# A graph attention kernel: one-hots built behind the scalings, edge lists reloaded by GpSimd

**Trace summary.** How to read it: one execution, slowest core, us unless ns; L and a number is a source line. 1 busy time by engine, 2 the same in 40 slices (tenths; PEclk the granted TensorE clock), 3 DMA queues, 4 the chain that set the end, 5 groups by cost and what they waited for, 6 DMA issues and landing times. The chain is left out here.

```text
span 6550.3 us, 103912 instructions
## 1 busy us (share of the span) xinstructions
PE 4910.4 (75%) x19579; PEld 2517.9 (38%) x19579; DVE 2990.7 (46%) x8434; ACT 1524.3 (23%) x5108; POOL 4516.2 (69%) x4746
## 2 busy tenths in 40 slices
PE   6677777777777776788888888887777777777776
PEld 5333333333333335444444444443333333333333
DVE  5655555555555557333333333333444444444444
ACT  3222222222222224111111111111222222222222
POOL 1466666666666655777777777776777777777775
PEclk8788787887878885888888888888888888888888
DMA  8444444444444436444444444443444444444443
GB/s 202 125 120 119 120 119 119 119 120 120 119 119 119 120 101 204 125 124 124 125 124 125 125 125 125 125 125 104 127 131 131 131 131 131 131 130 130 131 131 108
DMA packets 502804, 832.58 MB, mean 127 GB/s; under 512 B 172680, under 2 KB 343101, under 8 KB 502749
## 3 DMA queue, kind: packets, MB, share of 16 engines
q0 software_dynamic: 225712, 624.70, 33.7%
q1 hardware_dynamic: 232619, 168.31, 9.0%
q10 hardware_dynamic: 44418, 38.94, 1.9%
HBM read 773.37 MB, written 58.13 MB: 127 GB/s over the span
## 5 line engine op out<-in xcount | busy, mean ns | idle before, releaser
L694 POOL DMA_INDIRECT work<-table,idx x4689 | 4441.6, 947 | 1825.9 <-issue 1277.6
L1044 PE MATMUL wide<-work,hots 128*64 128x256 f32 (+1 forms) x9378 | 3077.9, 486 | 1199.5 <-DMA work<-table,idx 558.4
L1044 PEld LDWEIGHTS wide<-work,hots 128*64 128x64 f32 x9378 | 1488.0, 170 | 2488.4 <-issue 1995.9
L1652 DVE TENSOR_TENSOR sums<-sums,wide 128x128 f32 x782 | 225.5, 288 | 2046.8 <-PE wide L1060 1915.7
L790 ACT ACTIVATE group_sums<-wide 64x256 f32<-64x256 f32 (+1 forms) x1173 | 444.6, 379 | 1926.4 <-PE wide L1049 1915.2
L1049 PE MATMUL wide<-heads 64*64 64x256 f32 (+1 forms) x2346 | 870.5, 456 | 0.0
L1639 DVE TENSOR_SCALAR hots<-wide,rel_cols,heads 128x64 f32<-128x64 f32 x3126 | 811.2, 334 | 93.8 <-DVE sums L1652 89.8
L1060 PE MATMUL wide<-ident,group_sums 64*128 64x64 f32 x2346 | 381.0, 242 | 182.6 <-ACT group_sums L790 158.4
L1049 PEld LDWEIGHTS wide<-heads 64*64 64x64 f32 x2346 | 250.1, 149 | 606.4 <-issue 606.4
L1473 DVE TENSOR_TENSOR work<-work,wide 128x1024 f32<-128x1024 f32 x391 | 465.4, 1218 | 8.6 <-ACT wide L816 0.5
L789 ACT ACTIVATE heads<-wide 64x1 f32 (+1 forms) x391 | 63.6, 163 | 1560.2 <-PE wide L1049 1560.2
(11 more groups left out here) (193 smaller groups left out, 2724.1 us busy)
## 6 DMA issues: line engine op xcount, KB each, us to landing
heads<-table SPq DMA_DIRECT2D x1173, 64.0 KB
work<-table,idx POOLq DMA_INDIRECT x4689
heads<-rel_flat SPq DMA_DIRECT2D x130, 192.0 KB
table<-work SPq DMA_DIRECT2D x48, 264.0 KB, 2.2
table<-heads ACTq DMA_DIRECT2D x129, 96.0 KB
heads<-table SPq DMA_DIRECT2D x129, 96.0 KB, 2.6
out<-heads ACTq DMA_DIRECT2D x129, 96.0 KB
work<-in_x SPq DMA_DIRECT2D x48, 256.0 KB, 2.9
```

The costliest lines, as they stand in the source:

```text
L694: pool.indirect_dma_start(gathered(blk.slot, widths[r])[0:blk.rows, c, 0:row_widths[r]], None, tables[r], bass.IndirectOffsetOnAxis(ap=idx ...
L1044: mm = pe.matmul(banks[2 + half][0:WINDOW, 0:widths[r]], hot[blk.slot][0:rows, c * WINDOW:(c + 1) * WINDOW], gathered(blk.slot, widths[r]) ...
L1652: dve.tensor_tensor(win, win, new, ALU.add).then_inc(R[r]["added"], 1)
```

**Old kernel.**

| | before |
|---|---|
| median of 3 runs | 6561.34 us (6559.62 to 6565.71) |
| the profiled execution's own time | 6552.14 us, span 6550.3 us |
| mean granted TensorE clock | 0.818 |
| PE busy | 4910.4 us (75%) |
| DVE busy | 2990.7 us (46%) |
| ACT busy | 1524.3 us (23%) |
| POOL busy | 4516.2 us (69%), 4441.6 us of it in 4689 indirect gathers of 947 ns |

**Reference program.**

```python
# round 0: attention
h = jnp.einsum('ni,hio->hno', x, W)
edge_attn = leaky_relu(attn_src[:, src] + attn_dst[:, dst], 0.2)
edge_attn_exp = exp(edge_attn - max(edge_attn))
attn_sum = segment_sum(edge_attn_exp.T, dst, N)
out = segment_sum((edge_attn_exp / (attn_sum[dst].T + 1e-10))[..., None] * h[:, src], dst, N)
x = layernorm(x + (out + x))
# rounds 1 and 2: GCN, each followed by leaky and one more product
agg = segment_sum(w[:, None] * h[src], dst, N) + b
...
x = layernorm(x + leaky(concat([x, root2]) @ Wl + bl))
```

**Modification.** In the attention round, VectorE builds `hotT` of the next block where it built both, multiplies the rows by the probabilities, adds the last group of the block before, and builds `hot` of the next block last. In the first stage GpSimd reads the packed lists back (each row of the tile one contiguous piece of 13 x 128 edges), destinations and sources ahead of the weights; the edge lists are loaded ahead of the node features; the start of each group's window is spread at batch 45 of the table; the columns are turned two at a time through four banks; those of the weights are turned, stored, and the sums cleared, after the test that chooses between the windowed and the plain path.

```diff
-    RELOAD_AT, STORE_REL_AT = 32, FULL_TILES // T0 + 1
+    BASE_AT = 45
     PARTS0 = [(0, 28), (28, 44), (44, FULL_TILES // T0 + 2)]
-    STORE_PARTS_AT = [34, 47]
+    STORE_PARTS_AT = [40, 49]
...
+        w_stage, fv_stage = src_f, dst_f
...
-            def load_rows():
-
-                sp.wait_ge(scattered, 16 * 8)
-                sp.wait_ge(rows_zero, ROWS_ZERO)
-                sp.wait_ge(w0_ok, 1)
-                for rows, flat in ((dst_rows, flat_d), (src_rows, flat_s), (w_rows, flat_w), (fv_rows, flat_fv)):
-                    r3 = rows.rearrange("p (k e) -> p k e", k=ROWT)
-                    sp.dma_start(r3[:, 0:FT, :], flat[0:FT * P * P, :].rearrange("(k p e) o -> p k (e o)", p=P, e=P)).then_inc(rows_in, 16)
...
-            for bt in FIRST[0:2]:
-                load_x(bt)
             sp.wait_ge(rows_zero, RUNS_ZERO)
-            sp.wait_ge(w0_in, 16 * KB)
-            sp.wait_ge(a_in, 32)
             load_runs(run_d, dst, run_in)
             load_runs(run_s, src, run_in)
-            for bt in FIRST[2:X0]:
+            for bt in FIRST[0:X0]:
                 load_x(bt)
             load_runs(run_w, edge_weight, run_in)
             for bt in FIRST:
...
-                if bt.b == RELOAD_AT:
-                    load_rows()
-                if bt.b == STORE_REL_AT:
-                    sp.wait_ge(rows_f, 3)
-                    sp.dma_start(rel_flat.rearrange("(k p e) -> p k e", p=P, e=P), rel16.rearrange("p (k e) -> p k e", k=ROWT)).then_inc(w_saved, 16)
                 if bt.b in STORE_PARTS_AT:
                     store_part(STORE_PARTS_AT.index(bt.b))
+            sp.wait_ge(rows_f, 3)
+            sp.dma_start(rel_flat.rearrange("(p f) -> p f", p=P), rel16).then_inc(w_saved, 16)
             store_part(len(PARTS0) - 1)
 
-            sp.wait_ge(cols_done, 4 * ROWT)
-            sp.dma_start(w_cols, w_rows).then_inc(w_saved, 16)
-            sp.dma_start(fv_cols, fv_rows).then_inc(w_saved, 16)
+            sp.wait_ge(cols_done, COLS2)
+            sp.dma_start(w_cols, w_stage).then_inc(w_saved, 16)
+            sp.dma_start(fv_cols, fv_stage).then_inc(w_saved, 16)
...
-            def scatter_runs(half):
+            def scatter(half, done, *pairs):
 
                 at = slice(half * HALF, (half + 1) * HALF)
-                pool.wait_ge(packing, PLACED)
-                if half:
-                    pool.wait_ge(scattered, 16 * 4)
-                for flat, run in ((flat_d, run_d), (flat_s, run_s), (flat_w, run_w), (flat_fv, run_fv)):
+                for flat, run in pairs:
                     pool.indirect_dma_start(flat, bass.IndirectOffsetOnAxis(ap=run_off[half][:, 0:1], axis=0),
-                                            run[at, 0:RUN], None).then_inc(scattered, 16)
-
-            pool.wait_ge(consts_ok, N_CONSTS)
-            scatter_runs(0)
-            scatter_runs(1)
+                                            run[at, 0:RUN], None).then_inc(done, 16)
+
+            def load_rows(done, *pairs):
+
+                whole = FULL_ROWS * CPAD
+                for flat, rows in pairs:
+                    pool.dma_start(rows[0:FULL_ROWS, :], flat[0:whole, :].rearrange("(p e) o -> p (e o)", e=CPAD)).then_inc(done, 16)
+                    pool.dma_start(rows[FULL_ROWS:FULL_ROWS + 1, 0:KEPT - whole],
+                                   flat[whole:KEPT, :].rearrange("(p e) o -> p (e o)", p=1)).then_inc(done, 16)
+
+            edges, weights = ((flat_d, run_d), (flat_s, run_s)), ((flat_w, run_w), (flat_fv, run_fv))
+            pool.wait_ge(packing, PLACED)
+            scatter(0, scattered, *edges)
+            pool.wait_ge(scattered, 16 * 2)
+            scatter(1, scattered, *edges)
+            scatter(0, w_scattered, *weights)
+            pool.wait_ge(scattered, 16 * 4)
+            pool.wait_ge(rows_zero, ROWS_ZERO)
+            load_rows(rows_in, (flat_d, dst_rows), (flat_s, src_rows))
+            step = GROUP * P
+            pool.dma_start(base_raw[0:1, 0:GROUPS - 1], flat_d[0:(GROUPS - 1) * step, :].rearrange("(g e) o -> o g e", e=step)[:, :, 0],
+                           allow_slow_non_contiguous=True).then_inc(rows_in, 16)
+            pool.dma_start(base_raw[0:1, GROUPS - 1:GROUPS],
+                           flat_d[(GROUPS - 1) * step:(GROUPS - 1) * step + 1, :]).then_inc(rows_in, 16)
+            pool.wait_ge(w_scattered, 16 * 2)
+            scatter(1, w_scattered, *weights)
+            pool.wait_ge(w_scattered, 16 * 4)
+            load_rows(w_rows_in, (flat_w, w_rows), (flat_fv, fv_rows))
...
-            act.wait_ge(cols_done, 4 * ROWT)
             act.wait_ge(consts_ok, N_CONSTS)
-            act.activation(iota_p, iota_f[:, :], ACT.Copy).then_inc(iota_ok, 1)
+            act.wait_ge(packing, PLACED + 6)
+            act.wait_ge(scattered, 16 * 4)
+            act.wait_ge(w_scattered, 16 * 4)
+            act.activation(sums[:, 0:4 * RW], zero_win[:, 0:1].broadcast_to((P, 4 * RW)), ACT.Copy).then_inc(sums_zero, 1)
+            act.wait_ge(cols_done, COLS1)
+
+            def write_iota():
+                act.wait_ge(cols_done, COLS2)
+                act.activation(iota_p, iota_f[:, :], ACT.Copy).then_inc(iota_ok, 1)
...
-            def turn_cols(k):
-                at_least(pe, cols_done, 4 * (k - 1))
-                for j, rows in enumerate((dst_f, src_f, w_rows, fv_rows)):
-                    pe.transpose(banks[6 + k % 2][:, j * P:(j + 1) * P], rows[:, k * P:(k + 1) * P], ident[:, :]).then_inc(cols_turned, 1)
+            def turn_cols(first, pair, *tiles):
+
+                for i, k in enumerate(range(2 * pair, min(2 * pair + 2, ROWT))):
+                    for j, rows in enumerate(tiles):
+                        at = (i * 2 + j) * P
+                        mm = pe.transpose(banks[pair % 4][:, at:at + P], rows[:, k * P:(k + 1) * P], ident[:, :])
+                mm.then_inc(cols_turned, 1)
 
             for bt in FIRST:
                 mm_x(bt)
                 if bt.b + 2 < len(FIRST):
                     turn_x(FIRST[bt.b + 2])
-
-            pe.wait_ge(consts_ok, N_CONSTS)
-            pe.wait_ge(base_done, 3)
-            for k in range(ROWT):
-                mm = pe.matmul(banks[7][:, k:k + 1], base_wide[0:1, k * P:(k + 1) * P], ones[0:1, 0:1], start=True, stop=True)
-            mm.then_inc(base_mm, 1)
-            pe.wait_ge(rows_f, 2)
-            for k in range(ROWT):
-                turn_cols(k)
+                if bt.b == BASE_AT:
+
+                    pe.wait_ge(consts_ok, N_CONSTS)
+                    pe.wait_ge(base_done, 3)
+                    for k in range(ROWT):
+                        mm = pe.matmul(banks[7][:, k:k + 1], base_wide[0:1, :].rearrange("o (p k) -> o k p", k=ROWT)[:, k, :],
+                                       ones[0:1, 0:1], start=True, stop=True)
+                    mm.then_inc(base_mm, 1)
 
             pe.wait_ge(p0_row, len(FIRST))
             pe.wait_ge(base_done, 6)
             for j, row in enumerate((self_from, self_to)):
                 pe.matmul(banks[4 + j][:, 0:GROUPS], ones[0:1, :], row[0:1, :], start=True, stop=True).then_inc(base_mm, 1)
+            pe.wait_ge(rows_f, 2)
+            for pair in range(COLS1 // 2):
+                at_least(pe, cols_done, 2 * (pair - 3))
+                turn_cols(0, pair, dst_f, src_f)
 
             pe.wait_ge(span_step, 7)
             for j in (0, 1):
-                pe.transpose(banks[2][0:1, j * P:(j + 1) * P], worst[:, j:j + 1], ident[:, :]).then_inc(span_turned, 1)
-            pe.wait_ge(cols_done, 4 * ROWT)
+                pe.transpose(banks[6][0:1, j * P:(j + 1) * P], worst[:, j:j + 1], ident[:, :]).then_inc(span_turned, 1)
+            pe.wait_ge(w_rows_in, 16 * 4)
+            for pair in range(COLS1 // 2):
+                pe.wait_ge(cols_done, COLS1 + 2 * max(0, pair - 3))
+                turn_cols(1, pair, w_rows, fv_rows)
+            pe.wait_ge(cols_done, COLS2)
...
+            dve.wait_ge(w0_ok, 1)
+            for rows, pad in ((dst_rows, 2 * N), (src_rows, 0), (w_rows, 0.0), (fv_rows, 0.0)):
+                dve.memset(rows[P - 32:P, :], pad).then_inc(rows_zero, 1)
...
-            dve.wait_ge(scattered, 16 * 8)
-            dve.memset(sums[:, 0:RUNS_END], 0.0).then_inc(sums_zero, 1)
-
-            split_part(1)
-
-            dve.wait_ge(rows_in, 16 * N_ROW_DMAS)
+            dve.memset(sums[:, 4 * RW:RUNS_END], 0.0).then_inc(sums_zero, 1)
+
+            dve.wait_ge(rows_in, 16 * 6)
...
+            split_part(1)
             dve.wait_ge(base_mm, 1)
...
-            for k in range(ROWT):
-                dve.wait_ge(cols_turned, 4 * k + 4)
-                bank = banks[6 + k % 2]
-                for j, cols in enumerate((rel_cols, idx_cols, w_rows, fv_rows)):
-                    dve.tensor_copy(cols[:, k * P:(k + 1) * P], bank[:, j * P:(j + 1) * P]).then_inc(cols_done, 1)
             split_part(2)
+
+            def copy_cols(first, *tiles):
+
+                for pair in range(COLS1 // 2):
```

(68 more changed lines are left out.)

**Estimate beforehand.** The prediction took GpSimd to bound the attention round at 15.0 to 15.2 us a block. From 6561 us it took 245 us for the round and 30 us for the first stage, giving 6286 us, range 6240 to 6385 us.

**Effect.** The edit saved 3.0% of the run time.

| | before | after |
|---|---|---|
| median, us | 6560.48 (6557.83 to 6565.71, 4 runs) | 6362.81 (6358.26 to 6369.46, 4 runs) |
| profiled execution: time, span, us | 6552.14, 6550.3 | 6362.52, 6360.6 |
| mean granted TensorE clock | 0.818 | 0.827 |
| PE / DVE / POOL busy, us | 4910.4 / 2990.7 / 4516.2 | 4772.2 / 2985.5 / 4544.1 |
| block pitch in the attention round, us | 17.07 | 15.47 |

The ratio is 0.9699, with a 95% interval of 0.9682 to 0.9715: 3.0% faster, inside the forecast range and 77 us above the forecast. The pitch is the mean distance between the starts of two score additions (L1447 before, L1477 after) from 600 to 2000 us.

A forecast was written before the change was run, and what follows sets the result against it.

The forecast's parts named there:

- What held the round, and that the reordering frees it: Attention round: one-hots ahead of the first scaling leave TensorE idle 3.24 us a block; with only `hotT` ahead, that goes.
- `hot` moved behind the last addition costs nothing: Attention round, VectorE: the 0.95 us of `hot` moves behind the last addition, under TensorE's sum of the second group.
- GpSimd alone bounds the round at 15.0 to 15.2 us a block: Attention round: GpSimd, needing 15.03 us for 12 gathers, sets the block time after the change, 2.0 us less a block.
- TensorE's chain: Attention round: TensorE's work for a block falls from about 17.04 to 13.8 us once 3.24 us of idling goes.
- The gain forecast for the round, 245 us: Attention round: 2.0 us less in some 130 blocks is 260 us, with 15 us allowed for remaining waits.
- The first stage gives 30 us: First stage: 30 us gained, estimated from VectorE's idle 8.72 us and the 93.43 us in which GpSimd waits.
- the sync queue's wait: First stage: without the sync queue waiting for the scatters and issuing the reload, the table should end sooner; no separate size.
- VectorE's idle 8.72 us: First stage, before the first gather: VectorE idles 8.72 us for a product TensorE makes only behind the last batch; counted towards 30 us.
- The strongest case for a slower kernel: Attention round: `hotT`'s load or another release holds the scalings, `hot` adds 0.95 us a block: 6655 us; chance of slower 0.03.

**Why the prediction was right, and what it mis-sized.**

- **What held the round, and that the reordering frees it: right, and this is the main cause.** The prediction said that VectorE's two one-hots, the first of which waits for the sum that still reads the old one, stand ahead of the scalings and leave TensorE idle for 3.24 us a block, so that it frees GpSimd's buffer late. With only this order changed, on the old first stage, the kernel took 6341.7 us against 6556.0 us, 214 us less, which is the whole gain of 3.0%. The block pitch (from one block's scores to the next) fell from 17.07 to 15.43 us, and TensorE's idle time ahead of the first sum was gone. The pitch fell by half of the 3.24 us only, since GpSimd then sets most of it: TensorE now idles elsewhere, 2.1 us a block for the top scores and 1.4 us for the maximum. With only the old order put back, the pitch was 17.07 us again and the kernel 9 us slower than before.
- **`hot` moved behind the last addition costs nothing: right.** In the changed kernel it takes 0.95 us without a wait in every block, and VectorE then still waits 2.4 us in the mean (1.75 us at least) for the gathers before it can score.
- **GpSimd alone bounds the round at 15.0 to 15.2 us a block: mis-sized.** The pitch of the changed kernel is 15.47 us, 0.4 us a block above GpSimd's own pace. The prediction took TensorE's chain for 17.04 - 3.24 = 13.8 us and so below GpSimd's 15.03 us, and it added GpSimd's work and TensorE's as if they only overlapped. They are also linked in a loop: GpSimd may refill a block's third group only when TensorE has summed the third group of two blocks before, TensorE does so only behind the next block's maximum, and that needs the gathers just issued. The parts are four gathers of the third group (4.71 us), their landing (1.95 us), scores and maximum (3.36 us), the sum of the last group (4.54 us) and GpSimd's start (0.93 us). The loop holds GpSimd in about half of the blocks: the first gather of the third group is late in 48 of 90, and no other gather is. Three changes to the changed kernel (6362.8 us) bear on it. With the maximum found ahead of the first addition, the third part fell by 1.2 us, the late gathers to 6 of 90, the pitch to 15.21 us, and the kernel to 6312.4 us. With a load of 192 KB moved in among the last gathers, their landing took 0.74 us longer, and the pitch rose by 0.82 us to 16.29 us. With extra matmuls in TensorE's idle time, the sum of the last group fell to 3.67 us in the mean, the pitch to 15.37 us, and the kernel to 6340.7 us. The gain forecast for the round, 245 us, was 214 us when measured alone.
- **TensorE's durations were taken as they stood, and its clock changed them both ways.** The eight matmuls of a first group, which had stood behind the 3.24 us of idle time, went from 3.59 to 2.17 us in the mean. The sum of the last group went from 4.23 to 4.54 us, and that one is in the loop. It took 3.93 to 4.87 us in the changed kernel, where most of its matmuls ran at half the full clock (3.69 us for eight at a granted clock of 0.50, 2.01 us at 1.00), and down to 2.59 us with the idle time ahead of it filled. The prediction did not ask which clock its durations had. By the Trainium skill, "TensorE: Matmul & The Clock Gate", section "HAM oscillation — how this bites in real kernels", waits for data between short bursts of matmuls bring the clock back to half, and the next burst starts slow. The trace agrees in direction: eight matmuls of one shape took 3.69 us behind waits of 1.89 and 1.54 us, and 2.01 us straight behind that burst. The waits are for VectorE and shorter than those of the page's example; what decides here is the clock measured behind them.
- **The first stage gives 30 us: wrong.** Put alone in front of the old order, the new stage costs 9 us (6565.1 us against 6556.0 us, ratio 1.0015 with an interval of 1.0006 to 1.0025). The prediction read the sync queue's wait and VectorE's idle 8.72 us as time to be won. The first gather did come sooner, at 200.57 us instead of 210.56 us, but what counts is the first score, at 238.73 us instead of 229.81 us: VectorE waited 15.16 us for the first row of `hotT`, and only then cleared the sums (8.75 and 5.00 us), work that had run beside the first gathers before. The clearings were not moved alone, so that cause is read from the timelines. VectorE's idle 8.72 us also did not become work: it waited 19.98 us for the same product, though this came 11 us sooner (172.13 us against 183.38 us).
- **The strongest case for a slower kernel** (the load for `hotT` holds the scalings) did not come. VectorE waits at most 1.26 us for that load. With only the order changed on the old first stage it waited up to 2.46 us, and the pitch was no longer (15.43 us). With the load issued about 4.8 us sooner, counted from the score addition, the waits vanished, and the kernel became 101 us slower, as the load then fell among the gathers and their landing took longer.
- **The landing of the gathers, for which the prediction had no term.** By the Trainium skill, "DMA: Bandwidth & Descriptors", section "Anatomy of one DMA — SWDGE (gpsimd) path", a transfer issued by GpSimd has a fixed cost of about 2.0 us, mostly the receipt of the last write. The trace is near it: 1.95 us from the end of the last gather instruction to the addition that waits for it. It is no constant here, though: with the load of 192 KB among the gathers it was 2.69 us.

Taken together, 214 us won by the order and 9 us lost in the first stage make 205 us, against 198 us measured for the two together; the intervals of the three ratios, of 0.1 to 0.2% each, cover the rest. The two misses, 31 us in the round and 39 us in the stage, point the same way and make up most of the 77 us above the forecast; the range held the time because the order's gain is several times as large as either.

**What to carry to other kernels.**

When a bubble is taken away, the new pitch is not the larger of two engines' busy times: look for the loop that goes through both, from buffer release over refill and landing to the work that releases the next buffer. Its terms always add up to the pitch, so look for the gather that starts later than the engine's ordinary gap, and shorten one term to see whether the pitch follows. On an engine that works in order, put first what another engine waits for (here the maximum, and the operand of the scalings) and behind it what nobody waits for yet. A load moved sooner can land among transfers that are on the critical loop, and work moved behind a branch or a wait must be weighed by when the first dependent result comes, not by when the first gather starts.

**What the runs showed of the hardware.**

- Thirteen extra transposes a block, whose results nothing uses, made the kernel 22 us faster (16 us by the ratios): the granted clock of the round went from 0.83 to 0.88. Behind an idle stretch of 2.59 us the eight matmuls of a sum took 3.79 us, where the same eight took 2.01 us behind idle stretches of 1.20 and 0.66 us.
- A 192 KB load issued beside the last gathers of a block went with a landing of 2.69 us instead of 1.95 us; the pitch rose by 0.82 us and the kernel by 101 us in 131 blocks. That the transfers slow each other is likely and was not measured apart.
